# Graph attention: scores from float16 pairs, one scale for V, and the order of the first loads

## What was changed

The score operands become float16 pairs: U^T is scaled by a power of two from a bound, the product of the summed maxima of V and of W over the partitions, h is lifted by 2^8, and the mask addition multiplies the scores by the inverse (s_unscale). V has one scale for all columns; ScalarE splits off its high part and VectorE its low part. V is loaded whole ahead of the adjacency, all of it is transposed ahead of the first step, and the ring of adjacency buffers has 6 places for 5. GpSimd no longer scales or splits V.

```diff
-LEAST = 2.0 ** -100
-V_TOP = 2.0 ** 14
+LEAST = 2.0 ** -20
+TOP = 2.0 ** 14
+H_LIFT = 2.0 ** 8
-ADJ_RING = 5
+ADJ_RING = 6
-    SCALE_V = HALF
+    SPLIT_V = HALF + 3
+    SCALE_STEPS = 7
-        vt = sb("vt", [P, 2, BANK], F32)
-        ut_hi = sb("ut_hi", [P, N], F32R)
-        ut_lo = sb("ut_lo", [P, N], F32R)
+        vt = sb("vt", [P, N], F32)
+        ut_hi = sb("ut_hi", [P, N], F16)
+        ut_lo = sb("ut_lo", [P, N], F16)
-        h_hi = sb("h_hi", [P, 2, 2 * P], F32R)
-        h_lo = sb("h_lo", [P, 2, 2 * P], F32R)
+        h_hi = sb("h_hi", [P, 2, 2 * P], F16)
+        h_lo = sb("h_lo", [P, 2, 2 * P], F16)
...
 # SyncE
-            load_v(0)
+            for u in range(UNITS):
+                load_v(u)
             for n in range(ADJ_RING):
                 load_adj(n)
-                if n + 1 < UNITS:
-                    load_v(n + 1)
...
 # GpSimd
-            def scale_v(u):
-                pool.wait_ge(scale_ready, 1)
-                ...
-            def split_v(u):
-                ...
...
 # TensorE
+            def add_magnitudes():
+                pe.wait_ge(magnitude_ready, 2)
+                nc.tensor.matmul(ps_scores[:, 0, BANK:BANK + 2], ones[:], magnitude[:], start=True, stop=True
+                                 ).then_inc(bound_ready, 1)
...
-            transpose_v(0)
-            transpose_v(1)
+            for h in range(HALF):
+                transpose_v(h)
             project_v(0)
-            transpose_v(2)
             project_v(1)
+            add_magnitudes()
             for G in range(END):
...
-                if j == 0 and g + 3 < HALF:
-                    transpose_v(g + 3)
...
-                if G == SCALE_V:
-                    spread_scale()
...
 # ScalarE
             def split_ut(h):
                 cols = slice(h * BANK, (h + 1) * BANK)
                 act.wait_ge(ut_ready, h + 1)
-                nc.scalar.copy(ut_hi[:, cols], ps_ut(h)).then_inc(ut_hi_done, 1)
+                if h == 0:
+                    act.wait_ge(scale_step, SCALE_STEPS)
+                nc.scalar.activation(ut_hi[:, cols], ps_ut(h), ACT.Copy, scale=scale[:, 1:2]
+                                     ).then_inc(ut_hi_done, 1)
             def split_v(u):
                 cols = slice(u * UNIT, (u + 1) * UNIT)
-                act.wait_ge(v_scaled, u + 1)
-                nc.scalar.copy(v_hi[:, cols], v_stage[:, cols]).then_inc(v_hi_done, 1)
+                nc.scalar.activation(v_hi[:, cols], v_stage[:, cols], ACT.Copy, scale=scale[:, 0:1]
+                                     ).then_inc(v_hi_done, 1)
...
-                u, odd = divmod(G - SCALE_V - 3, 3)
+                u, odd = divmod(G - SPLIT_V, 3)
                 if odd == 0 and 0 <= u < UNITS:
                     split_v(u)
...
 # VectorE
+            def unit_of_v_max(u):
+                dve.wait_ge(v_loaded[u], 16)
+                nc.vector.tensor_reduce(v_unit_max[:, u:u + 1], v_stage[:, u * UNIT:(u + 1) * UNIT], AX_X, ALU.max,
+                                        apply_absolute_value=True).then_inc(v_max_done, 1)
+            def w_max():
+                ...
+            def v_max():
+                dve.wait_ge(v_max_done, UNITS)
+                nc.vector.tensor_reduce(magnitude[:, 0:1], v_unit_max[:], AX_X, ALU.max).then_inc(magnitude_ready, 1)
+            def make_scales():
+                ...
+                dve.wait_ge(bound_ready, 1)
+                step(nc.vector.tensor_scalar(bound[:], ps_scores[:, 0, BANK:BANK + 2], LEAST, None, ALU.max))
+                step(nc.vector.tensor_tensor(bound[:, 1:2], bound[:, 0:1], bound[:, 1:2], ALU.mult))
+                step(nc.vector.tensor_scalar(power[:].bitcast(I32), bound[:].bitcast(I32), EXPONENT_BITS, None,
+                                             ALU.bitwise_and))
+                step(nc.vector.reciprocal(inverse[:], power[:]))
+                step(nc.vector.tensor_scalar(scale[:], inverse[:], TOP, None, ALU.mult))
+                step(nc.vector.tensor_scalar(v_unscale[:], power[:, 0:1], 1.0 / TOP, None, ALU.mult))
+                step(nc.vector.tensor_scalar(s_unscale[:], power[:, 1:2], 1.0 / (TOP * H_LIFT), None, ALU.mult))
             def split_ut(h):
                 cols = slice(h * BANK, (h + 1) * BANK)
                 dve.wait_ge(ut_hi_done, h + 1)
-                nc.vector.tensor_tensor(ut_lo[:, cols], ps_ut(h), ut_hi[:, cols].bitcast(F32),
-                                        ALU.subtract).then_inc(ut_lo_done, 1)
+                nc.vector.scalar_tensor_tensor(out=ut_lo[:, cols], in0=ps_ut(h), scalar=scale[:, 1:2],
+                                               in1=ut_hi[:, cols], op0=ALU.mult, op1=ALU.subtract
+                                               ).then_inc(ut_lo_done, 1)
-            def block_max(h):
-                ...
-            def column_scale():
-                ...
+            def split_v(u):
+                cols = slice(u * UNIT, (u + 1) * UNIT)
+                dve.wait_ge(v_hi_done, u + 1)
+                nc.vector.scalar_tensor_tensor(out=v_lo[:, cols], in0=v_stage[:, cols], scalar=scale[:, 0:1],
+                                               in1=v_hi[:, cols], op0=ALU.mult, op1=ALU.subtract
+                                               ).then_inc(v_lo_done, 1)
...
-                    in1=adj_in[:, n % ADJ_RING, :].bitcast(F32), scale=1.0, scalar=LOWEST,
+                    in1=adj_in[:, n % ADJ_RING, :].bitcast(F32), scale=s_unscale[:, 0:1], scalar=LOWEST,
...
             normalise_first()
-            block_max(0)
-            block_max(1)
+            w_max()
+            for u in range(UNITS):
+                unit_of_v_max(u)
+            v_max()
+            make_scales()
             split_ut(0)
-            block_max(2)
             split_ut(1)
...
-                if j == 0 and g + 3 < HALF:
-                    block_max(g + 3)
...
-                if G == SCALE_V - 1:
-                    column_scale()
+                u, odd = divmod(G - SPLIT_V - 1, 3)
+                if odd == 0 and 0 <= u < UNITS:
+                    split_v(u)
```

More of the change, by code:

```diff
@@ L129, in gnn_attention @@
         ones = sb("ones", [P, P], F32)
[L130 to L133, removed]
+        v_unit_max = sb("v_unit_max", [P, UNITS], F32)
+        magnitude = sb("magnitude", [P, 2], F32)
+        bound = sb("bound", [P, 2], F32)
+        power = sb("power", [P, 2], F32)
+        inverse = sb("inverse", [P, 2], F32)
+        scale = sb("scale", [P, 2], F32)
         v_unscale = sb("v_unscale", [P, 1], F32)
-        v_diagonal = sb("v_diagonal", [P, P], F32)
-        v_scale = sb("v_scale", [P, P], F32)
+        s_unscale = sb("s_unscale", [P, 1], F32)
         x_ln = sb("x_ln", [P, 2, D], F32)
@@ L194, in gnn_attention @@
         exp_done = [sem("exp_a_done"), sem("exp_b_done")]
[L195 to L199, removed]
+        v_max_done = sem("v_max_done")
+        magnitude_ready = sem("magnitude_ready")
+        bound_ready = sem("bound_ready")
+        scale_step = sem("scale_step")
         plane_hi_done = sem("plane_hi_done")
@@ L335, in split_h @@
                 pool.wait_ge(h_scaled, 2 * j + 2)
-                nc.gpsimd.tensor_tensor(h_lo[:, j % 2, :], h_full[:], h_hi[:, j % 2, :].bitcast(F32),
-                                        ALU.subtract).then_inc(h_lo_done, 1)
-            def scale_v(u):
-                pool.wait_ge(scale_ready, 1)
-                v = v_stage[:, u * UNIT:(u + 1) * UNIT].rearrange("p (c d) -> p c d", d=D)
-                nc.gpsimd.tensor_tensor(v, v, v_scale[:].unsqueeze(1).to_broadcast([P, UNIT // P, D]), ALU.mult
-                                        ).then_inc(v_scaled, 1)
-            def split_v(u):
[L346 to L349, removed]
+                nc.gpsimd.tensor_tensor(h_lo[:, j % 2, :], h_full[:], h_hi[:, j % 2, :], ALU.subtract
+                                        ).then_inc(h_lo_done, 1)
             def split_planes(j, u):
@@ L377, in _ @@
                     split_h(j + 1)
[L378 to L382, removed]
         @block.tensor
@@ L406, in project_v @@
                     pe.wait_ge(ut_lo_done, h - 1)
-                nc.tensor.matmul(ps_ut(h), w_t[:], vt[:, h % 2, :], start=True, stop=True).then_inc(ut_ready, 1)
+                nc.tensor.matmul(ps_ut(h), w_t[:], vt[:, h * BANK:(h + 1) * BANK], start=True, stop=True).then_inc(ut_ready, 1)
             def scores(j, g):
@@ L526, in scale_h @@
                     act.wait_ge(h_lo_done, j)
-                nc.scalar.activation(h_full[:], ps_ht(j), ACT.Relu, scale=1.0 / TEMPERATURE).then_inc(h_scaled, 1)
+                nc.scalar.activation(h_full[:], ps_ht(j), ACT.Relu, scale=H_LIFT / TEMPERATURE).then_inc(h_scaled, 1)
                 if j >= 2:
                     act.wait_ge(scores_ready, 2 * UNITS * (j - 1))
-                nc.scalar.activation(h_hi[:, j % 2, :], ps_ht(j), ACT.Relu, scale=1.0 / TEMPERATURE
```

(51 more changed lines are left out.)

## What the kernel has to compute

```python
h = maximum(layernorm(x), 0)
anchor_adj = einsum('md,de,ne->mn', h, weight, V)
scores = where(adj > 0, anchor_adj, -2**32 + 1)
atten = softmax(scores / 0.07, axis=1)
y = x + atten @ V
```

## The kernel as it stood

| | before |
|---|---|
| time, median of 3 (lowest to highest) | 1033.79 us (1033.34 to 1034.34) |
| the profiled execution's own time, its span | 1033.69 us, 1031.9 us |
| TensorE matmul (PE) busy | 1007.8 us, 98% |
| TensorE weight load (PEld) busy | 835.0 us, 81% |
| VectorE (DVE) busy | 859.5 us, 83% |
| ScalarE (ACT) busy | 621.4 us, 60% |
| GpSimd (POOL) busy | 435.2 us, 42% |
| chain of waits that ended last | PE 93%, DVE 3%, POOL 2%, issue 1% |
| GpSimd's passes over V in that chain | v_stage L342 1%, v_lo L348 1% |
| HBM read | 160.50 MB, 159 GB/s over the span |

### Its profile

How to read it: one execution, slowest core, us unless ns; L and a number is a source line. 1 busy time by engine, 2 the same in 40 slices (tenths; PEclk the granted TensorE clock), 3 DMA queues, 4 the chain that set the end, 5 groups by cost and what they waited for, 6 DMA issues and landing times.

```text
span 1031.9 us, 20094 instructions
## 1 busy us (share of the span) xinstructions
PE 1007.8 (98%) x7083; PEld 835.0 (81%) x7083; DVE 859.5 (83%) x1664; ACT 621.4 (60%) x1113; POOL 435.2 (42%) x810
## 2 busy tenths in 40 slices
PE   7779999999999999999999999999999999999998
PEld 4458888888888888888888888888888888888887
DVE  6978888888888888888888888888888888888874
ACT  4356656566565656666566665656656665666665
POOL 1595444424434434344354244442443443434233
PEclk9979999999999999999999999999999999999999
DMA  8557778887798887888798888897888877888843
GB/s 277 154 143 212 206 201 199 216 199 199 196 205 219 193 201 206 204 190 218 200 203 207 201 208 195 204 216 198 201 196 212 214 185 208 206 205 205 197 90 68
DMA packets 219605, 202.72 MB, mean 196 GB/s; under 512 B 157936, under 2 KB 182640, under 8 KB 219504
## 3 DMA queue, kind: packets, MB, share of 16 engines
q1 hardware_dynamic: 219504, 201.43, 78.9%
HBM read 160.50 MB, written 3.15 MB: 159 GB/s over the span
## 4 chain that ended last, share of the span: by engine, by line
PE 93%; DVE 3%; POOL 2%; issue 1%; ACT 0%; DMA 0%; DVEq 0%; POOLq 0%
PE ps_pt L437 18%; PE ps_scores L421 12%; PE ps_scores L423 12%; PE ps_out L460 12%; PE ps_scores L422 12%; PE ps_out L462 12%; PE ps_out L461 12%; POOL v_stage L342 1%; DVE probs L677 1%; POOL v_lo L348 1%; DVE ut_lo L639 1%; PE ps_out L475 1%; PE ps_out L393 0%; PE ps_out L407 0%; DVE v_block_max L644 0%
## 5 line engine op out<-in xcount | busy, mean ns | idle before, releaser
L540 ACT CAST pt_hi<-ps_pt 128x512 f16<-128x512 f32 x432 | 251.8, 584 | 363.0 <-PE ps_pt L437 356.1
L697 DVE TENSOR_TENSOR pt_lo<-ps_pt,pt_hi 128x512 f16<-128x512 f32 x432 | 296.1, 687 | 148.9 <-ACT pt_hi L540 148.7
L677 DVE CUSTOM_DVE_ANT_0 probs<-ps_scores,adj_in 128x1024 f32<-128x1024 f32 x288 | 350.0, 1215 | 3.4 <-PE ps_scores L423 1.1
L548 ACT ACTIVATE probs<-probs,exp_bias 128x1024 f32<-128x1024 f32 x288 | 332.5, 1155 | 2.8 <-DVE exp_bias L691 0.8
L360 POOL CAST planes<-probs 128x256 f16<-128x256 f32 x288 | 107.3, 401 | 495.8 <-issue 495.8
L421 PE MATMUL ps_scores<-ut_hi,h_hi 128*128 128x512 f32 x576 | 277.1, 481 | 7.0 <-DVE unit_max L677 5.9
L437 PEld LDWEIGHTS ps_pt<-ident,probs 128*128 128x128 f32 x1728 | 215.4, 141 | 63.3 <-DVE pt_lo L697 4.0
L437 PE MATMUL ps_pt<-ident,probs 128*128 128x128 f32 x1728 | 260.4, 273 | 5.2 <-DVE pt_lo L697 3.0
L460 PE MATMUL ps_out<-pt_hi,v_hi 128*128 128x256 f16 x864 | 237.3, 275 | 0.0
L462 PE MATMUL ps_out<-pt_lo,v_hi 128*128 128x256 f16 x864 | 235.9, 273 | 0.0
L461 PE MATMUL ps_out<-pt_hi,v_lo 128*128 128x256 f16 x864 | 235.9, 273 | 0.0
(11 more groups left out here) (66 smaller groups left out, 661.3 us busy)
## 6 DMA issues: line engine op xcount, KB each, us to landing
adj_in<-adj SPq DMA_DIRECT2D x288, 512.0 KB, 4.4
x_ln<-x SPq DMA_DIRECT2D x24, 128.0 KB, 4.8
v_stage<-v SPq DMA_DIRECT2D x6, 512.0 KB, 7.8
x_res<-x SPq DMA_DIRECT2D x24, 128.0 KB, 3.3
y<-out_sb SPq DMA_DIRECT2D x24, 128.0 KB, 3.2
planes_t<-planes SPq DMA_TRANSPOSE x144, 4.9
w_sb<-w SPq DMA_DIRECT2D x1, 64.0 KB, 1.9
```

What stands on the lines that cost most here:

```text
L540: nc.scalar.copy(pt_hi[:, t % PT_RING], ps_pt[:, t % 2]).then_inc(pt_hi_done, 1)
L548: nc.scalar.activation(piece, piece, ACT.Exp, bias=exp_bias[:, b:b + 1], scale=1.0, accum_out=unit_sum[:, b, u:u + 1]).then_inc(exp_done[b ...
L677: nc.vector.tensor_tensor_reduce(out=probs[:, slot[j, b, u], :], in0=ps_scores[:, n % 2, :], in1=adj_in[:, n % ADJ_RING, :].bitcast(F32), ...
L697: nc.vector.tensor_tensor(pt_lo[:, t % PT_RING], ps_pt[:, t % 2], pt_hi[:, t % PT_RING], ALU.subtract).then_inc(pt_lo_done, 1)
```

## Forecast, written ahead of the run

TensorE was taken as the limit from about 70 to 1000 us. The sum was 1033.8 - 32 (float16 scores) + 2 (waits) - 9 (start) = 995; predicted 994 us, range 982 to 1008.

## Measured

The edit saved 2.8% of the run time.

| | before | after |
|---|---|---|
| time, median of 4 (lowest to highest) | 1033.67 us (1033.34 to 1034.34) | 1004.82 us (1004.49 to 1004.92) |
| profiled execution, its span | 1033.69 us, 1031.9 us | 1004.92 us, 1003.1 us |
| ratio of the times (95% interval) | | 0.972 (0.9708 to 0.9732) |

The kernel is faster by 28.85 us. These lines are from the page of the changed kernel: the engines' busy time, the chain that ended last, and its three score groups (busy us, mean ns of one, then idle before and what ended it).

What follows compares the result with a forecast made beforehand.

Steps and rivals of the forecast that it cites:

- The main mechanism: Steady steps on TensorE: float16 score matmuls take 0.213 to 0.22 us for 0.235, saving 26 to 37 us, 32 taken.
- the start: Before the steady state: later first scores are given back, GpSimd's passes over V go, 9 us gained.
- VectorE follows: Steady state: VectorE's share rises from 0.86 to about 0.89 and it should still keep up with TensorE.
- the allowance for it: Steady state: a few us of new waits as VectorE follows, 2 us taken off the gain.
- The feared case: Steady state and start: VectorE cannot follow, the 32 us are not won, the start costs 7: 1041 us; slower: 0.03.
- The step that failed: Start: six units without block maxima give the late first scores back; GpSimd's passes over V gone, 9 us gained.
- (1): Start: first scores, at 12.61 us before, come at 18 to 20 us, after V's load, maxima and eight VectorE steps.
- (2): Units of the first half: VectorE without block maxima gives back about 1.2 us each for six.
- (3): End of the start: first product with V near 61 us for 69.86, 9 us gained.

## Afterwards

### Why the prediction was right, and where it was wrong

The prediction was 994 us, in a range of 982 to 1008 (its terms add up to 995); measured were 1004.82 us from 1033.67. The main mechanism was right, and one term of the sum, the start, was wrong.

**The main cause, right.** In steady state TensorE is busy without a gap, so the time follows what its matmuls cost. A float16 score matmul of 512 columns costs 0.216 us, one in fp32r 0.235. The forecast was 0.213 to 0.22, and 26 to 37 us for the whole, 32 taken. Putting float16 into the kernel before and nothing else took 1004.03 us, 30.0 less than before; putting fp32r back into the changed kernel took 1034.51, a ratio of 1.0007 (0.9998 to 1.0016) to before. So the type of the score operands makes the whole net gain; the rest of the change comes to nothing net. The Trainium skill, "TensorE: Matmul & The Clock Gate", section "Wait — 56ns, not 53.3ns?", puts the distance of back-to-back matmuls at N/2.4 GHz plus about 2.5 ns, 215.7 ns for 512 columns; the float16 scores agree with it at 0.216 us. The fp32r ones do not: 0.235 us, and, by a run of the kernel before in which two of the three score matmuls of a step took 384 columns for 512 and a step became 0.116 us shorter, 0.454 ns a column, 9% over one column a cycle of 2.4 GHz.

**VectorE follows, right, and the allowance for it not needed.** Its share was forecast at 0.89 and measured at 178.29 of 200 us. With float16 alone it was 175.91; the rest came with something that was not in the forecast, the mask addition, which takes 1276 ns for 1215 where it reads its scale from memory. Two us were set aside for new waits of TensorE; between 100 and 980 us there were 0.5. The 32 us for the float16 matmuls were 2 too many and the allowance of 2 was hardly needed: that their net, 30, is what float16 alone brought is luck. The feared case, that VectorE cannot follow and the time ends at 1041 us, did not come; even with the step of 1.586 us in the run with 384 columns it kept up, busy 360.29 of 400 us.

**The start, wrong: 9 us gained were forecast, and nothing net was gained.** The step that failed said that the late first scores are given back once VectorE no longer takes block maxima between the first units, and that the end of GpSimd's passes over V is then clear profit. Three things were mis-sized. (1) The first scores, at 12.61 us before, were put at 18 to 20 us and came at 21.84: behind the last part of V (landed at 15.7) stand its transposes, two projections, the sum over the partitions, seven short VectorE steps that end at 20.0, and then still ScalarE's and VectorE's halves of the split. (2) Each of the first six units, the pieces of 1024 columns with one mask addition, was to give back the 1.2 us of its block maxima. They gave back 2.75 in all: the delay was 9.75 us at the first mask addition and 7.00 at the sixth. Before the change the chain ran there almost only through VectorE, block maxima included:

```profile
26.10 0.60 DVE v_block_max L644
26.70 0.60 DVE ut_lo L639
27.30 0.60 DVE adj_in L666
```

After it VectorE was no longer all that these units waited for. It was busy 16.19 us in 20:40 for 18.66 before, and the chain runs through projections on TensorE, splits on ScalarE and work on VectorE in turn:

```profile
27.35 0.87 PE ps_out L392 x2
...
28.24 0.70 ACT ut_hi L552
...
29.63 1.27 DVE probs L671
```

TensorE was slower there too. It had been nearly idle from 18.7 to 21.8 us, and then the granted clock fell, to 0.80 in 20:24 and 0.77 in 24:28; with constant scales it was 1.00 in both. How much of the delay is the clock's, no run shows.

(3) The first product with V was to come at 61 us for 69.86. It came at 69.14. The start was still late: with constant scales and V loaded in turns with the adjacency, where the first scores come at 12.79 us, the product came at 61.40, as forecast. Even so that kernel was only 6.9 us faster than float16 alone, not 9, and its chain stayed on VectorE up to 68.45 us. For VectorE has taken over work: the low part of V costs it six passes of 1.2 us, as much as the twelve block maxima of 0.6 us that it lost, and in 60:80 it is busy 19.64 us in the changed kernel for 13.51 before. The granted clock in 60:80 did rise, from 0.69 to 1.00, but TensorE got only 94 matmuls started there for 86.

The runs give these terms their sizes. Without GpSimd's passes, with constant scales instead of maxima and in the old order of loads the kernel took 997.15 us, 6.9 less than with float16 alone; that takes in the passes, the block maxima, the new split of V and the sixth buffer, and their shares stay open. Loading and transposing V first put 3.3 us on (1000.41). Making the scales from the data put another 4.4 on (1004.82, measured apart from the others, with the kernel before at 1033.67 and not 1034.06 us). So the start is 6.9 gained and 7.7 paid. With that in place of the 9, and without the 2 for waits, the sum is 1034.06 - 30.0 - 6.9 + 7.7 = 1004.9; it must close, as each term is the difference of two measured times.

### What to carry to other kernels

Where one engine is busy without a gap, a few per cent on its commonest instruction are worth more than a whole stage tidied at the start: about 0.018 us on each of 1728 score matmuls made 30.0 us, and the whole new start nothing net. When work is taken off one engine in a fill phase, do not credit it until the chain of that phase has been followed with the work gone, as the next link, here TensorE to ScalarE to VectorE in turn, may leave most of it unused; and count what the engine is given in exchange. A value that needs all of an input puts its loading, its reduction and its short dependent steps in front of everything; here that cost 7.7 us, and the rest of the new start saved 6.9.

### What the runs showed of the hardware

- An fp32r matmul of 512 columns costs 0.235 us and a float16 one 0.216 at 2.4 GHz, but both cost 0.43 at 1.2 GHz. The chain of the kernel before (fp32r) and that of the changed kernel (float16), each in a stretch at the lower clock:

```profile
69.01 0.43 PE ps_scores L422
```

```profile
24.86 0.43 PE ps_scores L407
```

  With two of the three score matmuls at 384 columns for 512, a step of the fp32r kernel was 0.116 us shorter, 0.454 ns for each column left out. So in these runs the extra time of fp32r goes with the columns and shows at the full clock only. What limits it no run shows.

- The mask addition takes 1276 ns where its scale is read from a column of memory, and 1215 where it is a constant of the instruction; it costs nothing here, since VectorE has slack in the steady state: the changed kernel with fp32r put back, which has the slower addition, took 1.0007 of the time before.

- VectorE and GpSimd slow each other. VectorE's mask pass of 1024 elements takes 0.68 us alone; the one in the changed kernel that ran beside GpSimd's subtraction of the planes took 1.16, and that pair of subtractions took 2.72 us for 1.30 elsewhere. In the kernel before, the nine mask passes between 41 and 71 us, where GpSimd works on V, took 0.87 to 2.09 us. VectorE's, then GpSimd's timeline of the changed kernel:

```profile
60.35 0.68 DVE L660 TENSOR_SCALAR adj_in<-adj_in 128x1024 f32<-128x1024 int32 x1
...
63.59 1.16 DVE L660 TENSOR_SCALAR adj_in<-adj_in 128x1024 f32<-128x1024 int32 x1
```

```profile
62.55 2.72 POOL L354 TENSOR_TENSOR planes<-probs,planes 128x256 f16<-128x256 f32 x2
```

  The Trainium skill, "GPSIMD Engine Reference", section "1. Specifications", says that the two engines share their SBUF interfaces, with contention for VectorE instructions in a 2-port perf mode or with two SBUF inputs. This trace agrees as far as the mask pass takes 1.16 us for 0.68; it has one SBUF input, and in which mode it ran no view shows.
